# Requests for transfers shared between two queues, broadcasts put amid them, and the order of a step changed

## The diff under test

SyncE asks for the broadcast of the reciprocals of a tile in the middle of the next tile's transfers, no longer behind its own (only the last tile of a row stays as it was). ScalarE asks for 4 of the 16 transfers of tiles 0 to 3 and 7: for tiles 0 to 3 at the start of the following step, for tile 7 late in step 0 of the next unit. The semaphore of the reciprocals' way out becomes two. `parts_of` splits the scores of a step into parts in the first unit of a row too, from tile 2 on, and puts three (SBANKS) of them ahead of the projection from tile 4 on, where it was tile 5. The rounding of the landed probabilities moves in steps 2 to 4 to the head of the step (up to 4 on each engine), as in the other steps, and VectorE does the rest of its subtractions (`low_probs`) ahead of the transposes, of which in step 1 only one. ScalarE's and VectorE's parts of `k` of the next unit's tile 0 come earlier in step 7. `scale_qk`, by VectorE in all steps, is not touched.

```diff
 BLOCKS, SQUARE = 4, 32
 LAG = 2
 HIGH_SLOTS = 4
-LANDS_LATE = range(LAG, LAG + 3)
 HOMES = 2 * TILES - 1
 HOME_AT = [HOMES - 1 - i if i % 2 else 0 for i in range(TILES)]
 PER_TURN = BLOCKS * BLOCKS * 16
...
         qk_high, qk_low = sem("qk_high"), sem("qk_low")
         probs_turned = sem("probs_turned")
         probs_high, probs_low = sem("probs_high"), sem("probs_low")
-        rec_done, rec_out = sem("rec_done"), sem("rec_out")
+        rec_done, rec_out = sem("rec_done"), [sem("rec_out0"), sem("rec_out1")]
         weighed, att_scaled = sem("weighed"), sem("att_scaled")
         att_high, att_split = sem("att_high"), sem("att_split")
         out_proj, y_added = sem("out_proj"), sem("y_added")
...
         def parts_of(i, first):
 
             chunks = G * HEAD_CHUNKS[i] if i < TILES else 0
-            if first or not chunks:
+            if first and i < LAG or not chunks:
                 return 0, 0, chunks
-            return (SBANKS, 2 * SBANKS, chunks) if i > HT else (0, SBANKS, chunks)
+            return (SBANKS, 2 * SBANKS, chunks) if i >= HT else (0, SBANKS, chunks)
+
+        def sent_by_act(i, k):
+
+            return k == BLOCKS - 1 and i in (TILES - 1, *range(HT))
+
+        def block_of(i, a, b):
+
+            homes = pT_lo[:, HOME_AT[i]:HOME_AT[i] + i + 1, :].bitcast(F32).rearrange("p j (a n) -> p j a n", a=BLOCKS)
+            return homes[b * SQUARE:(b + 1) * SQUARE, :, a], by_chunk[i % 2][a * SQUARE:(a + 1) * SQUARE, 0:i + 1, b]
 
         def early(t):
 
...
                 alone(rec_done, t)
                 if t > 2:
                     alone(rec_back[slot], (t - 1) // 2 * 16)
-                sp.dma_start(rec_out_at[slot].rearrange("g p -> p g"), rec[:, i % 2, :], allow_slow_non_contiguous=True).then_inc(rec_out, 16)
-
-            def turn_probs(U, i):
+                sp.dma_start(rec_out_at[slot].rearrange("g p -> p g"), rec[:, i % 2, :], allow_slow_non_contiguous=True).then_inc(rec_out[slot], 16)
+
+            def rec_home(U, i):
+
+                t = tile(U, i)
+                slot = t % 2
+                alone(rec_out[slot], (t + 1) // 2 * 16)
+                if t > 2:
+                    alone(att_split, t - 2)
+                sp.dma_start(att[i % 2][:, :], rec_out_at[slot:slot + 1].rearrange("a g p -> a (g p)").to_broadcast([P, G * P])
+                             ).then_inc(rec_back[slot], 16)
+
+            def turn_probs(U, i, first):
 
                 t = tile(U, i)
                 alone(probs_turned, t * G)
                 if t > 2:
                     alone(weighed, homes_free(U, i))
-                homes = pT_lo[:, HOME_AT[i]:HOME_AT[i] + i + 1, :].bitcast(F32).rearrange("p j (a n) -> p j a n", a=BLOCKS)
                 for a in range(BLOCKS):
+                    if a == BLOCKS // 2 and not (first and i == 0):
+                        rec_home(U - (i == 0), (i - 1) % TILES)
                     for k in range(BLOCKS):
-                        b = (a + k) % BLOCKS
-                        sp.dma_start(homes[b * SQUARE:(b + 1) * SQUARE, :, a], by_chunk[i % 2][a * SQUARE:(a + 1) * SQUARE, 0:i + 1, b]
-                                     ).then_inc(probs_back[t % 2], 16)
-
-            def rec_home(U, i):
-
-                t = tile(U, i)
-                slot = t % 2
-                alone(rec_out, t * 16)
-                if t > 2:
-                    alone(att_split, t - 2)
-                sp.dma_start(att[i % 2][:, :], rec_out_at[slot:slot + 1].rearrange("a g p -> a (g p)").to_broadcast([P, G * P])
-                             ).then_inc(rec_back[slot], 16)
+                        if not sent_by_act(i, k):
+                            to, what = block_of(i, a, (a + k) % BLOCKS)
+                            sp.dma_start(to, what).then_inc(probs_back[t % 2], 16)
 
             for b in range(B):
                 def loads(U, i, last):
...
                 def attention(U, first, last):
                     for i in range(TILES):
                         rec_away(U, i)
-                        turn_probs(U, i)
-                        rec_home(U, i)
+                        turn_probs(U, i, first)
+                        if last and i == TILES - 1:
+                            rec_home(U, i)
                         loads(U, i, last)
 
                 def load_chunk(c, k, half):
...
                 act.wait_ge(att_scaled, U * TILES + i - LAG)
                 act.activation(attT_hi[:, :], att[(i - LAG - 1) % 2][:, :], ACT.Copy).then_inc(att_high, 1)
 
+            def send_probs(U, i):
+                t = tile(U, i)
+                act.wait_ge(probs_turned, t * G)
+                if t > 2:
+                    act.wait_ge(weighed, homes_free(U, i))
+                for a in range(BLOCKS):
+                    for k in range(BLOCKS):
+                        if sent_by_act(i, k):
+                            to, what = block_of(i, a, (a + k) % BLOCKS)
+                            act.dma_start(to, what).then_inc(probs_back[t % 2], 16)
+
             def high_o(U, part, used):
                 if part == 0:
                     act.wait_ge(o_in, (U + 1) * 16)
...
                 def step(U, i, first, last):
                     if not (first and i <= LAG):
                         high_att(U, i)
+                    if 0 < i <= TILES:
+                        send_probs(U, i - 1)
                     N, n = U + (i + 1) // TILES, (i + 1) % TILES
                     V, p = U - (i < LAG), (i - LAG) % TILES
                     ahead, between, chunks = parts_of(i, first)
...
                             if n:
                                 high_k(N, n, first)
 
-                    if i not in LANDS_LATE:
-                        for j in highs[:HIGH_SLOTS]:
-                            high_probs(V, p, j)
-                        highs = highs[HIGH_SLOTS:]
+                    for j in highs[:HIGH_SLOTS]:
+                        high_probs(V, p, j)
+                    highs = highs[HIGH_SLOTS:]
                     for h in heads[:ahead // 2]:
                         exp(U, i, h)
                     heads = heads[ahead // 2:]
-                    if first:
+                    if not between:
                         turned()
                     if not (last and i >= TILES - 2):
                         squares(U + (i + 2) // TILES, (i + 2) % TILES, first and i + 2 < TILES)
...
                         act.wait_ge(qkv_in, (U + 1) * 16)
                         for c in range(2):
                             high_w(U + 1, c)
-                    if not first:
+                    if between:
                         turned()
-                    if i in LANDS_LATE:
+                    if i == 0 and not first:
+                        send_probs(U - 1, TILES - 1)
                         for j in highs:
                             high_probs(V, p, j)
                         highs = []
...
                         for j in highs:
                             high_probs(V, p, j)
                         highs = []
+                    if i == TILES - 1 and not last:
+                        high_k(U + 1, 0, False)
                     for h in heads[-1:]:
                         exp(U, i, h)
-                    if i == TILES - 1 and not last:
-                        high_k(U + 1, 0, False)
                     if first and i == 0 and U == 0:
                         for t in range(HT, HT + 2):
                             high_x(0, t)
...
                 t = tile(U, i)
                 dve.wait_ge(exped, t * G)
                 if t > 2:
-                    dve.wait_ge(rec_out, (t - 2) * 16)
+                    dve.wait_ge(rec_out[t % 2], (t - 1) // 2 * 16)
                 dve.reciprocal(rec[:, i % 2, :], row_sum[:, i % 2, :]).then_inc(rec_done, 1)
 
             def low_probs(U, i, j):
...
                     V, p = U - (i < LAG), (i - LAG) % TILES
                     lows = [] if i >= TILES + LAG or first and i < LAG else list(range(p + 1))
                     heads = list(range(G)) if chunks else []
-                    if i not in LANDS_LATE:
-                        for j in lows[:HIGH_SLOTS]:
-                            low_probs(V, p, j)
-                        lows = lows[HIGH_SLOTS:]
+                    for j in lows[:HIGH_SLOTS]:
+                        low_probs(V, p, j)
+                    lows = lows[HIGH_SLOTS:]
                     if first and i == 0:
                         early_norms(tile(U, 2))
                     if first and i == 1 and U == 0:
...
                         low_q(N, n, first and n)
                         if n:
                             low_k(N, n, first)
-                    if i in LANDS_LATE:
-                        for j in lows[:2]:
-                            low_probs(V, p, j)
-                        lows = lows[2:]
                     if not (first and i <= LAG):
                         if first and i == LAG + 1:
                             dve.wait_ge(y_free, b + 1)
```

(16 more changed lines are left out.)

## The computation

```python
q = rms(xn @ Wq.T)  # 32 heads of 128
k = rms(xn @ Wk.T)  # 8 heads: 4 query heads share one
v = xn @ Wv.T
scores = q @ k.T / sqrt(128) + slope[head] * (pos_k - pos_q)   # later keys masked
s = (softmax(scores) @ v) @ Wo.T
g = silu((silu(xn @ w_gate.T) * (xn @ w_up.T)) @ w_down.T)     # inner size 1376
out = x + s * g
```

## The kernel as it stood

| what | value |
|---|---|
| time, median of 2 runs (lowest, highest) | 2395.69 us (2378.86, 2412.51) |
| the profiled execution: time, span | 2400.67 us, 2398.9 us |
| mean granted TensorE clock in it | 0.977 of full speed |
| TensorE matmul busy | 2229.6 us, 93% of the span |
| VectorE busy | 1797.2 us, 75% |
| ScalarE busy | 1333.0 us, 56% |
| GpSimd busy | 816.1 us, 34% |
| chain that ended last: TensorE, SyncE's queue, VectorE | 58%, 14%, 11% |
| transfers of SyncE's queue, share of 16 DMA engines | 60.7% |

### One profiled run, no edit

The page is one execution under the profiler, slowest core; times in us unless marked ns, Lnnn a source line. Parts: engine busy times, 40 slices in busy tenths (PEclk is TensorE's granted clock), DMA queues, the critical chain, the costliest instruction groups (busy, mean ns, idle before and its releaser), DMA issues.

```text
span 2398.9 us, 36949 instructions
## 1 busy us (share of the span) xinstructions
PE 2229.6 (93%) x10928; PEld 1860.4 (78%) x10928; DVE 1797.2 (75%) x3788; ACT 1333.0 (56%) x3700; POOL 816.1 (34%) x2053
## 2 busy tenths in 40 slices
PE   6899989999999999799988999999999999998998
PEld 5778778877787877678877787878787878786887
DVE  5788879897979797832457888888888888887132
ACT  3556556565656565543345565666666666564333
POOL 1323333333333333244514142423342424231443
PEclk8899989999999999899999999999999999999999
DMA  2685948575748594833317658586758677767223
GB/s 93 111 124 96 143 86 134 106 130 111 132 100 137 107 133 98 144 105 138 128 44 129 104 108 132 109 132 114 123 118 120 133 108 133 104 108 139 100 98 105
DMA packets 432681, 277.08 MB, mean 116 GB/s; under 512 B 104672, under 2 KB 399712, under 8 KB 428512
## 3 DMA queue, kind: packets, MB, share of 16 engines
q1 hardware_dynamic: 432480, 274.72, 60.7%
HBM read 119.12 MB, written 4.46 MB: 52 GB/s over the span
## 4 chain that ended last, share of the span: by engine, by line
PE 58%; SPq 14%; DVE 11%; issue 7%; ACT 4%; POOL 4%; DMA 3%; ACTq 0%; DVEq 0%; POOLq 0%
SPq L281 13%; PE out_ps L410 10%; PE out_ps L422 9%; PE score_ps L396 6%; PE score_ps L484 5%; PE qkv_ps L484 5%; PE even_ps L373 4%; PE qkv_ps L373 4%; PE third_ps L396 3%; DVE probs L806 3%; DVE probs L817 3%; PE even_ps L500 2%; DMA pT_lo<-probs 2%; DVE pT_lo L829 2%; PE qkv_ps L374 2%
## 5 line engine op out<-in xcount | busy, mean ns | idle before, releaser
L572 ACT ACTIVATE probs<-probs,low_min 128x896 f32<-128x896 f32 (+7 forms) x512 | 395.6, 783 | 146.5 <-DVE low_min L806 142.6
L829 DVE TENSOR_TENSOR pT_lo<-pT_lo,pT_hi 128x512 fp32r<-128x512 f32 x576 | 373.8, 687 | 115.2 <-ACT pT_hi L580 115.1
L580 ACT ACTIVATE pT_hi<-pT_lo 128x512 fp32r<-128x512 f32 x576 | 331.1, 624 | 145.2 <-PE out_ps L410 90.1
L817 DVE STREAM_TRANSPOSE probs<-probs 128x896 f32<-128x896 f32 (+7 forms) x512 | 372.1, 753 | 0.0
L1037 POOL TENSOR_SCALAR rs_x<-sq_sum 128x5 f32<-128x5 f32 x122 | 29.9, 245 | 936.4 <-ACT natural L548 934.1
L410 PE MATMUL out_ps<-pT_hi,kv_hi 128*128 128x512 f32 x576 | 241.7, 420 | 58.6 <-issue 42.7
L585 ACT ACTIVATE attT_hi<-att 128x512 fp32r<-128x512 f32 x128 | 81.0, 633 | 349.3 <-DVE att L837 349.3
L806 DVE CUSTOM_DVE_ANT_0 probs<-score_ps,rel_sb,slope 128x384 f32<-128x384 f32 (+5 forms) x352 | 204.1, 590 | 35.6 <-PE score_ps L396 16.6
L410 PE MATMUL out_ps<-pT_lo,kv_hi 128*128 128x512 f32 x576 | 230.3, 400 | 0.0
L410 PE MATMUL out_ps<-pT_hi,kv_lo 128*128 128x512 f32 x576 | 230.1, 399 | 0.0
L422 PE MATMUL out_ps<-o_hi,attT_hi 128*128 128x512 f32 x512 | 213.7, 417 | 9.6 <-DVE attT_lo L844 9.6
(11 more groups left out here) (201 smaller groups left out, 6088.8 us busy)
## 6 DMA issues: line engine op xcount, KB each, us to landing
qkv_raw<-w_ffn_dram SPq DMA_DIRECT2D x44, 768.0 KB, 4.2
att<-rec_out_at SPq DMA_DIRECT2D x128, 256.0 KB, 4.7
pT_lo<-probs SPq DMA_DIRECT2D x256, 128.0 KB
pT_lo<-probs SPq DMA_DIRECT2D x256, 112.0 KB
pT_lo<-probs SPq DMA_DIRECT2D x256, 96.0 KB
qkv_raw<-w_qkv_dram SPq DMA_DIRECT2D x15, 1536.0 KB
pT_lo<-probs SPq DMA_DIRECT2D x256, 80.0 KB
o_raw<-w_o_dram SPq DMA_DIRECT2D x16, 1024.0 KB
```

The source lines that it names most:

```text
L572: act.activation(row, row, ACT.Exp, scale=-1.0, bias=low_min[:, i % 2, h, HEAD_CHUNKS[i] - 1:HEAD_CHUNKS[i]], accum_out=row_sum[:, i % 2, ...
L580: act.activation(pT_hi[:, (U * TURNS + n) % HIGH_SLOTS, :], home(i, j).bitcast(F32), ACT.Copy).then_inc(probs_high, 1)
L817: dve.transpose(row, row).then_inc(probs_turned, 1)
L829: dve.tensor_tensor(out=home(i, j), in0=home(i, j).bitcast(F32), in1=pT_hi[:, (U * TURNS + n) % HIGH_SLOTS, :].bitcast(F32), op=ALU.subtra ...
```

## Expected

TensorE was taken as the limit, busy 2229.6 of 2398.9 us, so at most 169 us could be won. The sum was 2395.7 - 18 (scores) - 10 (weighing) + 3 (ScalarE's requests), about 2371 us, range 2330 to 2405.

## On the chip

The edit cost 0.75% of the run time.

The changed kernel takes 2411.83 us (median of 32 runs, 2399.68 to 2422.03), the kernel before 2393.92 us (31 runs): a ratio of 1.0075, 95% interval 1.0063 to 1.0088, so some 18 us slower. The profiled execution has a span of 2409.4 us at a granted clock of 0.973 (0.977 before).

The account below looks back on a forecast made before the run.

Parts of the forecast that it names:

- less one broadcast request now in the middle: SyncE's queue: tiles with four fewer requests land about 2.6 us sooner, less one broadcast request; no separate size given.
- Scores in the first units: First unit of each row: splitting the scores' burst wins half of some 38 us of TensorE's bank waits, about 18 us.
- Weighing that waits for landings: TensorE's weighing of values, waiting 42.7 us: sooner landings in five of eight tiles win a quarter, about 10 us.
- ScalarE's requests: ScalarE asking for four transfers in 80 steps: 208 us in all, mostly in idle time, charged 3 us net.
- The way in which I thought it could be slower: Steps 2 to 4: early splits hold ScalarE 1 us in 48 steps, 21 us exposed; about 2465 us; slower by over 2%: 0.09.

## Review

### Why the prediction was wrong

The kernel took 2411.8 us where 2371 us were forecast, outside the range of 2330 to 2405.

**The main cause.** The broadcasts of the reciprocals came too late. VectorE starts each step with the scaling that needs them, and everything of that step on VectorE stands behind it. Before, a broadcast was asked for right behind its own tile's transfers, 17.1 us ahead of its use (median of 128 in the trace), and landed in 4.7 us. Asked for in the middle of the next tile's transfers, it has 9.2 us and takes 6.8. VectorE waited 35.9 us for broadcasts over the run and SyncE, which needs the reciprocals' place in DRAM again, 39.0 us; neither waited for them before. With the broadcast put back behind its own tile's transfers and all else of the change kept, the kernel took 2374.99 us, 0.987 of the time before. With the broadcast asked for half a tile earlier, ahead of the next tile's transfers, it has 13.9 us, VectorE's wait fell to 2.6 us, SyncE's to 3.1 us, and the kernel took 2379.53 us, 0.997 of the time before, against 1.0075 as changed. Both kernels ask for the same transfers, this one only for the broadcasts earlier, and the two intervals don't touch, so this 1.0% goes with the lateness, as far as ratios from different chips can be compared. With the broadcast behind and another 256 KB amid each tile's transfers, for which no engine waited, it took 2376.74 us, 0.995, so bytes amid the transfers alone don't turn the change into a loss. In the traces 38.5 us lie between the kernel with the late broadcast and the one with the broadcast ahead: 18.8 us in step 0 of the 14 units that are not a row's first (14 x 1.34 us), 9.9 us in the rest of these units and 9.8 us up to the end of the two first units. What isn't shown is how the loss divides between VectorE's wait and SyncE's, which end together.

**The step that failed** is the one that took the moved broadcast for a price of one request ("less one broadcast request now in the middle"). The transfer has a reader, and the move takes half of its lead: for tile 6 of one unit it was asked for 9.7 us before its use (525.93 and 535.63 us), where the kernel before has 21.2 us (519.72 and 540.87) and the one with the broadcast behind 19.2 us (508.47 and 527.63). That term was not in the sum. By the ratios it is worth some 24 us (1.0%, between the broadcast amid and ahead) to 50 us (2.1%, between amid and behind); the kernels compared ran on different chips, and part of the larger number may be theirs.

**Scores in the first units: near in size, not by the wait that was priced.** I counted 18 us from splitting the burst in which the scores of a tile came in the first unit of each row. One of the 14 other units showed only 0.8 us of the 51.5 us that TensorE waited for a free score bank, so some 38 us had to lie in the first units. In the trace before only 25.0 us lie in the stretches up to the end of the two first units; the other 26.5 us lie in the 14 units behind, 1.9 us each. After the change it is 13.2 us, and these stretches are 13.7 us shorter. With the transfers' order undone and the new order of work on the engines alone they are 14.9 us shorter (542.1 to 527.2 us), and the kernel took 2389.36 us, 0.993 of the time before. But TensorE's idle time in them fell by only 1.2 us there (58.3 to 57.1 us); the rest is that the same number of matmuls was busy for 13.7 us less, at a granted clock of 0.92 and 0.98 in the two rows' stretches, 0.90 and 0.97 before. That is one profiled execution of each kernel, so whether the new order raised the clock stays open, and with it whether the 18 us were more than luck. Over the whole run the wait went up, from 51.5 to 56.1 us: the 14 other units lost more than the first ones won.

**Weighing that waits for landings: the wrong row.** I took a quarter of TensorE's 42.7 us of "issue" before the weighing as the gain. The row rose to 67.5 us in the changed kernel and to 60.2 us in the one with the broadcast behind, which is faster than before. It doesn't price the landing. Tiles 1 to 3 do land 2.0 to 2.4 us sooner after their last transpose (15.0 to 12.9, 15.1 to 12.7, 16.2 to 13.9 us, means of 12 units); I had 2.6 us. Tile 0 lands 0.7 us sooner. But tile 7, for which ScalarE waits on the landing both before and after, lands 19.6 us after its last transpose where it was 17.7.

**ScalarE's requests: the wrong sign.** I charged 3 us net. Its 320 requests took 234 us (208 forecast), and still they are a gain: without them the changed kernel took 2470.23 us, 1.0249 of the time before against 1.0075, which is some 42 us. With the broadcasts behind it is 2389.36 against 2374.99 us, with intervals that overlap. They shorten what SyncE has to ask for, and what it asks for behind them comes sooner: without them the broadcasts were asked for 8.2 us before their use, with them 9.2 us (medians), and landed no more slowly. The Trainium skill, "DMA: Bandwidth & Descriptors", section "Issuing engines are not separate DMA queues", says that asking from several engines only saves the time that it takes to ask. These medians agree: what was saved is time to ask, and here a broadcast with a waiting reader stood behind it.

**The way in which I thought it could be slower** was ScalarE, held in steps 2 to 4 by transfers that had not landed. Those three steps took 39.15 us before and 38.92 us after in a middle unit: steps 2 and 3 grew by 0.26 and 0.37 us, step 4 shrank by 0.86 us. As a net loss it didn't happen.

The forecast of a 1% gain (2371 of 2395.7) is what the change gives without the move of the broadcast: 0.987 of the time before, interval 0.981 to 0.992. That the two agree is largely luck: in that kernel the scores' wait fell by 6.2 us where 18 were counted, the weighing's rose by 17.5 us where it was to fall by 10, and ScalarE's requests, a cost in the sum, look like a gain.

**What stays open.** Why tile 7 lands 1.9 us later in the changed kernel. All three kernels with the broadcast amid have it (19.4 to 20.0 us), asked for first it is 18.8 us, with it behind 17.9 us, and with other bytes amid 17.5 us. So bytes alone, with DRAM as their end, don't explain it. Its last request is no later (10.8 us after the last transpose, 11.8 before); the landing behind that takes 8.8 us where it took 5.9. Step 1 is 0.7 us longer than in the kernel with the broadcast behind, about 10 us in 14 units.

Nor is it shown why a broadcast lands in 6.8 and 7.6 us amid and ahead of the next tile's transfers and in 4.7 to 4.9 us behind its own. And 1% lies between the broadcast ahead (0.997) and behind (0.987), which ran on two chips; no run tells how much of it is the chip.

### What to carry to other kernels

A transfer's price is not its request: ask who waits for it, how long before its use it was there, and how much of that lead is left at the new place. Here a small transfer with an early reader did well right behind its own tile's batch, 17 to 18 us ahead of its use, and badly amid the next batch, with 9 us. A row of waits that has the right name isn't yet a price: here the two that grew most belong to a faster kernel too, and the 35.9 us that went with the loss were on an engine that wasn't the limit, at the head of its step. And one quiet unit is no sample: the waits that it lacked lay in units of its own kind as much as in the first ones.

### What the runs showed of the hardware

With 12% more bytes amid the transfers (310.68 MB for 277.10) the kernel took 2376.74 us, level with 2374.99 us without them on another chip, and the largest tile landed no later, others up to 2.2 us later. A broadcast of 256 KB landed in 4.7 us (median) behind its tile's batch with a pause after it, in 6.8 us amid the next tile's batch and in 7.6 us just ahead of it. ScalarE's request is cheap as a rule and dear at times: four took 2.51 us together in this piece of the changed kernel, and over its 320 requests the median was 0.63 us and the longest 3.35 us.

```profile
657.90 2.51 ACTq L606 DMA_DIRECT2D pT_lo<-probs  x4
```

Chips differ by more than the change: the kernel before took 2386.10 us on one and 2408.85 us on another, 1%. Only ratios on the same chip are to be compared closely.
